# Graph part on unsplit fp32 operands, with a new order of loads and units

## The diff under test

The graph part's operands stay fp32 and unsplit: the adjacency, the normalised x, both graph weights and the intermediates yz and h1. Each product is one fp32 matmul where it was three fp32r ones; only the small bias product v, with the row sums, stays fp32r, and it now follows w. The second bias is added on VectorE in the step that moves z out of PSUM (before: a matmul b). Only the graph part's result is split into hin_hi and hin_lo. The adjacency is the second load, x comes in four pieces, Wg0 alone ahead of the other graph weights. The seven LSTM weight remainders (lw) move from GpSimd to VectorE; those of the expert weights (ew) stay on GpSimd. The copy of the even tokens on GpSimd is split in two, each of which waits for its own half of the states. The expert layer's buffers hm have storage of their own. The order of units is new on all engines. The function fill, the ScalarE path J/ev and the list HI_ON_SCALAR are added and not used by the orders.

```diff
 ORDER = {
     "PE":
-        "warm y0 rs y1 v0 w0 v1 b0 v2 w1 b1 z0 y3 z1 y2 v3 w3 b3 a0 a1 w2 z3 X10 b2 z2 a3 X00 a2 X30 X20 X40 X41 "
-        "Et0 X50 H41 X51 Ex0 H51 El0 Ew00 Ew01 X60 Eo0 X61 Et1 Eb00 Eb01 H61 Eb02 Ex1 X62 El1 Eb03 H62 Eq00 Eo1 "
...
+        "warm y0 rs y1 w0 w1 v0 v1 y3 z0 y2 w3 z1 v3 a0 z3 a1 a3 w2 v2 X10 X30 z2 X00 a2 X20 X40 X50 Et0 X41 H41 X51 "
+        "Ex0 H51 El0 Ew01 Ew00 X60 Eo0 X61 Et1 Eb00 H61 Eb01 X62 Ex1 Eb02 Eb03 El1 H62 Eq00 Eo1 Eq01 Eb10 Eb11 X63 "
...
     "ACT":
-        "table adj lh0 gw lh1 sums y0 lw0 y1 w0 lh3 w1 lw1 z0 lh2 y3 lw2 lw3 z1 y2 w3 lw4 lw5 a1 w2 z3 a0 lw6 G10 "
-        "z2 a3 T10 G00 a2 T00 G30 G20 T30 G40 T20 T40 ew0 ew1 eb G50 T50 G41 Ex0 T41 G51 T51 ew2 G60 T60 Eo0 Em00 "
...
+        "table loads bg0 sums y0 y1 lw0 lw1 w0 w1 lw2 lw3 y3 lw4 lw5 w3 y2 a0 lw6 a1 a3 w2 ew0 G10 G30 T10 G00 a2 T00 "
+        "T30 ew1 G20 T20 G40 T40 G50 eb T50 G41 Ex0 T41 G51 T51 G60 T60 Eo0 Em00 G61 Em01 T61 Ex1 Em02 ew2 ew3 Em03 "
...
     "DVE":
-        "ls0 ls1 ln0 ls2 ll0 ln1 ls3 ll1 gb sums y0 ln3 y1 w0 ll3 ln2 w1 ll2 z0 y3 z1 y2 w3 a1 eb0 z3 w2 eb1 a0 "
-        "C10 eb2 z2 a3 K10 C00 L10 a2 K00 L00 C30 eb3 C20 K30 eb4 C40 K20 L30 L20 K40 Es0 L40 C50 En0 K50 C41 L50 "
...
+        "ls0 ln0 ls1 ls2 ln1 ls3 gb ln2 sums ln3 z0 lw1 lw3 z1 lw2 lw5 z3 lw0 a1 lw4 a3 eb0 lw6 eb1 a0 C10 z2 eb2 C30 "
+        "K10 C00 L10 a2 K00 L00 K30 C20 L30 eb3 K20 L20 eb4 C40 Es0 K40 C50 L40 En0 K50 C41 L50 Ex0 K41 Ep0 C51 Eg0 "
...
     "Pool":
-        "const lp0 lp1 adj gbias gw lp3 lp2 lw0 lw1 lw2 lw3 lw4 lw5 mask e11 lw6 e13 e10 e12 e20 even p0 ew0 ew1 e30 "
-        "e23 e21 e22 e31 p1 ew2 ew3 e4 p2 p3",
+        "const mask lp0 lp1 gbias lp2 lp3 ew0 e11 e13 e10 e12 e20 ev0 p0 ev1 e30 e23 e21 e22 e31 p1 ew1 ew2 ew3 e4 p2 "
+        "p3",
 }
@@ sync
-            for n, j in enumerate((slice(0, KT), slice(KT, 2 * KT), slice(2 * KT, TILES))):
-                sp.dma_start(x_nat[:, j, :], x_v[:, j, :]).then_inc(x_loaded[n], 16)
-                if n == 1:
+            for u in range(GB):
+                j = slice(u * KT, u * KT + KT)
+                sp.dma_start(x_nat[:, j, :], x_v[:, j, :]).then_inc(x_loaded[u], 16)
+                if u == 0:
                     sp.dma_start(adj_raw[:, :], adjT_d).then_inc(adj_loaded, 16)
-            sp.dma_start(gw_raw[:, :], gnn_w_d).then_inc(gw_loaded, 16)
+                elif u == 1:
+                    sp.dma_start(gw_raw[:, 0:P], gnn_w_d[:, 0:P]).then_inc(wg0_loaded, 16)
+            sp.dma_start(gw_raw[:, P:3 * P], gnn_w_d[:, P:3 * P]).then_inc(gw_loaded, 16)
@@ tensor
+            def adjacency(o, src):
+
+                for k in range(KT):
+                    mm = nc.tensor.matmul(o, src(k), adj_raw[:, k * T:k * T + T], start=(k == 0), stop=(k == KT - 1))
+                return mm
...
                 if kind == "y":
-                    pe.wait_ge(adj_hi_made, 1)
-                    pe.wait_ge(xn_hi_made[b], 1)
-                    mm = adjacency(even, lambda k: xn_hi[:, b * KT + k, :], lambda k: xn_lo[:, b * KT + k, :], (xn_lo_made[b], 1))
+                    pe.wait_ge(adj_loaded, 16)
+                    pe.wait_ge(xn_made[b], 1)
+                    mm = adjacency(even, lambda k: xn[:, b * KT + k, :])
...
                 elif kind == "w":
-                    pe.wait_ge(gw_lo_made, 1)
+                    pe.wait_ge(wg0_loaded, 16)
                     pe.wait_ge(gnn_hi[b], 1)
-                    nc.tensor.matmul(odd, gw_hi[:, 0:P], yz_hi[:, b, :], start=False, stop=False)
-                    nc.tensor.matmul(odd, gw_lo[:, 0:P], yz_hi[:, b, :], start=False, stop=False)
-                    pe.wait_ge(gnn_lo[b], 1)
-                    mm = nc.tensor.matmul(odd, gw_hi[:, 0:P], yz_lo[:, b, :], start=False, stop=True)
+                    nc.tensor.matmul(odd, gw_raw[:, 0:P], yz[:, b, :], start=True, stop=False)
+                    return
...
                 elif kind == "z":
+                    pe.wait_ge(gw_loaded, 16)
                     pe.wait_ge(gnn_hi[b], 2)
...
+                        mm = nc.tensor.matmul(even[:, j * P:j * P + P], h1[:, b, j * P:j * P + P], gw_raw[:, P:2 * P], start=True, stop=True)
+                else:
+                    pe.wait_ge(gnn_lo[b], 1)
+                    mm = adjacency(odd, lambda k: yz[:, b, k * P:k * P + P])
@@ scalar
+                if name == "loads":
+                    nc.scalar.dma_start(bg1_all[:, :], gnn_w_d[0:1, 3 * P:4 * P].to_broadcast([P, P])).then_inc(bg1_loaded, 16)
...
-                if kind in "wa":
-                    dst = (h1_hi if kind == "w" else hin_hi)[:, b, :]
-                    nc.scalar.activation(dst, src, ACT.Relu).then_inc(gnn_hi[b], 1)
-                else:
-                    hi_of(yz_hi[:, b, :], src).then_inc(gnn_hi[b], 1)
+                if kind == "y":
+                    nc.scalar.copy(yz[:, b, :], src).then_inc(gnn_hi[b], 1)
+                elif kind == "w":
+                    nc.scalar.activation(h1[:, b, :], src, ACT.Relu).then_inc(gnn_hi[b], 1)
+                else:
+                    nc.scalar.activation(hin_hi[:, b, :], src, ACT.Relu).then_inc(gnn_hi[b], 1)
@@ vector
+                elif kind == "lw":
+
+                    dve.wait_ge(lw_hi_made, u + 1)
+                    lo_of(lw_lo[:, u, :], lw_raw[:, u, :], lw_hi[:, u, :]).then_inc(lw_lo_made[u], 1)
...
+                if kind == "z":
+                    dve.wait_ge(gnn_ready[b], 3)
+                    dve.wait_ge(bg1_loaded, 16)
+                    by_tile = lambda v: v.rearrange("p (j h) -> p j h", j=KT)
+                    nc.vector.tensor_tensor(by_tile(yz[:, b, :]), by_tile(bank[2 * b][:, 0:T]), bg1_all[:, :].unsqueeze(1).to_broadcast([P, KT, P]),
+                                            ALU.add).then_inc(gnn_lo[b], 1)
```

More of the change, by code:

```diff
@@ L58 @@
 WIDEST = T // 3 * GB
+HI_ON_SCALAR = []
 def batches(k):
@@ L203, in gnn_lstm_moe @@
         ident16 = sb("ident16", [P, P], BF16)
-        ones_r = sb("ones_r", [P, P], F32R)
+        ones = sb("ones", [P, P])
         ones16 = sb("ones16", [3 * E, P], BF16)
@@ L214, in gnn_lstm_moe @@
         adj_raw = sb("adj_raw", [P, KT * T])
-        gw_raw = sb("gw_raw", [P, 4 * P])
+        gw_raw = sb("gw_raw", [P, 3 * P])
         lb_raw = sb("lb_raw", [P, 2, 4 * MP])
         eb_raw = sb("eb_raw", [3 * E, HE + P + E])
-        adj_hi, adj_lo = hi_lo("adj", [P, KT * T])
-        gw_hi, gw_lo = sb("gw_hi", [P, 4 * P], F32R), sb("gw_lo", [P, 2 * P], F32R)
+        bg0_rows = sb("bg0_rows", [P, P], F32R)
+        bg1_all = sb("bg1_all", [P, P])
         lw_hi, lw_lo = hi_lo("lw", [P, 7, 4 * P])
@@ L236, in gnn_lstm_moe @@
         xn = sb("xn", [P, TILES, P])
-        xn_hi, xn_lo = hi_lo("xn", [P, TILES, P])
-        yz_hi, yz_lo = hi_lo("yz", [P, GB, T])
-        h1_hi, h1_lo = hi_lo("h1", [P, GB, T])
+        yz, h1 = sb("yz", [P, GB, T]), sb("h1", [P, GB, T])
         hin_hi, hin_lo = hi_lo("hin", [P, GB, T])
@@ L265, in gnn_lstm_moe @@
         ohT = sb("ohT", [4 * E, TOK], BF16)
-        hm_hi, hm_lo = ([t[:, b:b + 2, :].rearrange("p b t -> p (b t)") for t in ts for b in (0, 2)] for ts in ((yz_hi, h1_hi), (yz_lo, h1_lo)))
-        NHM = len(hm_hi)
+        NHM = 4
+        hm_hi, hm_lo = ([sb(f"hm_{part}{n}", [P, HALF], F32R) for n in range(NHM)] for part in ("hi", "lo"))
         out_sb = x_nat[:, :, :].rearrange("p j d -> p (j d)")
@@ L275, in gnn_lstm_moe @@
         row_ps = bank[7]
-        x_loaded = sems("x_loaded", 3)
-        adj_loaded, gw_loaded, lb_loaded = sem("adj_loaded"), sem("gw_loaded"), sem("lb_loaded")
+        x_loaded = sems("x_loaded", GB)
+        adj_loaded, wg0_loaded, gw_loaded, lb_loaded, bg1_loaded = (sem(n) for n in ("adj_loaded", "wg0_loaded", "gw_loaded", "lb_loaded", "bg1_loaded"))
         lw_loaded = sems("lw_loaded", 4)
@@ L283, in gnn_lstm_moe @@
         const_made = sem("const_made")
[L284 to L287, removed]
+        bg0_hi_made = sem("bg0_hi_made")
+        lw_hi_made, lw_lo_made = sem("lw_hi_made"), sems("lw_lo_made", len(LSTM_WEIGHTS))
+        ew_hi_made, ew_lo_made = sem("ew_hi_made"), sems("ew_lo_made", 4)
         gbias_made = sem("gbias_made")
@@ L292, in gnn_lstm_moe @@
         ln1_stat, ln1_moments, ln1_var, ln1_rstd = (sems(n, GB) for n in ("ln1_stat", "ln1_moments", "ln1_var", "ln1_rstd"))
-        xn_made, xn_hi_made, xn_lo_made = (sems(n, GB) for n in ("xn_made", "xn_hi_made", "xn_lo_made"))
+        xn_made = sems("xn_made", GB)
         gnn_ready, gnn_hi, gnn_lo = (sems(n, GB) for n in ("gnn_ready", "gnn_hi", "gnn_lo"))
@@ L306, in gnn_lstm_moe @@
         stored = sem("stored")
-        even_made = sem("even_made")
+        even_made = sems("even_made", 2)
         N_CONST = 12
@@ L335, in h_final, with h_of_step @@
             return [h_of_p3, h_of_p4][p - 3][:, :]
+        def h_of_step(k, i):
+            u, N = BUFFER[k], width(k, i)
+            if k < PAIR0:
+                return h_final(k, i), lambda v: as_tokens(v, k), hp_hi[:, k, :, :], hp_lo[:, k, :, :]
```

(115 more changed lines are left out.)

55 lines of the change are left out of this document (15 added, 40 removed), and 15 rows, old and new, of the table ORDER.

## The computation

```python
# x [32, 256, 128]; adj [256, 256]
h = layernorm(x)
h = relu(adj @ (h @ Wg0 + bg0))            # per batch
h = relu(adj @ (h @ Wg1 + bg1))
for p in range(1, 5):                      # LSTM over windows of p tokens, zero initial state
    nw = 256 // p
    last = lstm_last(Wih[p-1], Whh[p-1], bih[p-1], bhh[p-1], h[:, :nw*p].reshape(-1, p, 128))
    h[:, p-1 : nw*p : p] = last            # the last hidden state replaces the window's last token
x = x + h
xf = layernorm(x).reshape(-1, 128)
e = argmax(xf @ router_w.T + router_b)     # one of 32 experts for each token
x = x + relu(relu(xf @ W1[e] + b1[e]) @ W2[e] + b2[e])
```

## The kernel as it stood

| what | before |
|---|---|
| time, median of 3 | 101.07 us |
| the profiled execution | 100.94 us, span of the slowest core 99.2 us |
| spans of the eight cores | 97.2 to 99.2 us |
| PE busy | 88.0 us (89%), 619 matmuls |
| DVE busy | 72.9 us (74%) |
| ACT busy | 55.1 us (56%) |
| POOL busy | 37.6 us (38%) |
| chain that ended last | PE 59%, DVE 17%, DMA 6%, ACT 5%, POOL 4% |

### One profiled run, no edit

The page is one execution under the profiler, slowest core; times in us unless marked ns, Lnnn a source line. Parts: engine busy times, 40 slices in busy tenths (PEclk is TensorE's granted clock), DMA queues, the critical chain, the costliest instruction groups (busy, mean ns, idle before and its releaser), DMA issues.

```text
span 99.2 us, 1866 instructions; the slowest of 8 cores (97.2 to 99.2 us)
## 1 busy us (share of the span) xinstructions
PE 88.0 (89%) x619; PEld 80.1 (81%) x619; DVE 72.9 (74%) x197; ACT 55.1 (56%) x131; POOL 37.6 (38%) x68
## 2 busy tenths in 40 slices
PE   4954999999975998399899999999999999998980
PEld 1313989999956997289799999999999999897970
DVE  0527798849999939989178998979898686674830
ACT  5033559889979576163457748483826672503700
POOL 6475855996613999084008105134000000300000
PEclk9999999999997599855799999999999999999999
DMA  1999999400000000000000000000001001000101
GB/s 56 140 218 296 293 342 322 174 0 7 3 3 0 3 0 0 0 0 7 0 0 0 0 0 0 7 0 3 0 0 60 0 0 53 0 0 0 60 0 53
DMA packets 2425, 5.20 MB, mean 52 GB/s; under 512 B 400, under 2 KB 1264, under 8 KB 2288
## 3 DMA queue, kind: packets, MB, share of 16 engines
q1 hardware_dynamic: 2416, 5.09, 17.9%
HBM read 4.56 MB, written 0.52 MB: 51 GB/s over the span
## 4 chain that ended last, share of the span: by engine, by line
PE 59%; DVE 17%; DMA 6%; ACT 5%; POOL 4%; issue 4%; SPq 1%; POOLq 0%; DVEq 0%
PE bank L522 11%; PE bank L523 10%; PE bank L524 10%; DMA x_nat<-in_x_nat 6%; PE bank L753 4%; PE bank L676 3%; PE bank L681 3%; PE bank L677 3%; ACT gact L851 3%; DVE xn L920 2%; DVE hp_hi L1014 2%; PE bank L550 2%; PE bank L655 2%; PE bank L687 2%; DVE hf L1015 1%
## 5 line engine op out<-in xcount | busy, mean ns | idle before, releaser
L851 ACT ACTIVATE gact<-bank,gbias 128x256 f32<-128x256 f32 (+1 forms) x52 | 21.4, 490 | 10.9 <-PE bank L681 5.5
L434 POOL TENSOR_TENSOR x2T<-h_of_p,xT 128x64 f32<-128x64 f32 (+6 forms) x18 | 7.2, 430 | 12.2 <-DVE h_of_p L1015 12.2
L522 PE MATMUL bank<-xn2T_hi,ew_hi 128*128 128x256 f32 x32 | 11.8, 368 | 0.0
L407 POOL TENSOR_TENSOR ve<-mv,eps 128x2 f32<-128x2 f32 x8 | 1.9, 239 | 25.0 <-DVE mv L915 24.9
L414 POOL TENSOR_TENSOR lw_lo<-gact,lw_hi 128x512 fp32r<-128x512 f32 x7 | 8.9, 1289 | 2.3 <-ACT lw_hi L795 2.3
L523 PE MATMUL bank<-xn2T_hi,ew_lo 128*128 128x256 f32 x32 | 9.5, 298 | 0.0
L524 PE MATMUL bank<-xn2T_lo,ew_hi 128*128 128x256 f32 x32 | 9.5, 297 | 0.0
L857 ACT ACTIVATE tc<-cell 128x256 f32<-128x256 f32 (+1 forms) x15 | 6.4, 432 | 5.2 <-DVE cell L992 4.6
L676 PE MATMUL bank<-hs_hi,lw_hi 128*128 128x256 f32 (+1 forms) x28 | 7.7, 302 | 0.5 <-DVE hs_hi L1014 0.5
L906 DVE SCALAR_TENSOR_TENSOR h_lo<-bank,h_hi 128x512 fp32r<-128x512 f32 (+1 forms) x12 | 7.1, 594 | 1.0 <-ACT h_hi L871 0.9
L753 PE MATMUL bank<-ohT,b_sel 128*128 128x256 bf16 x32 | 7.8, 279 | 0.0
(11 more groups left out here) (172 smaller groups left out, 305.1 us busy)
## 6 DMA issues: line engine op xcount, KB each, us to landing
gact<-in_lstm_w SPq DMA_DIRECT2D x3, 512.0 KB, 9.1
ew_raw<-in_expert_w SPq DMA_DIRECT2D x1, 1040.0 KB, 13.1
xT<-in_xT SPq DMA_DIRECT2D x1, 512.0 KB, 10.6
out_x<-x_nat SPq DMA_DIRECT2D x4, 128.0 KB, 1.9
x_nat<-in_x_nat SPq DMA_DIRECT2D x2, 128.0 KB, 2.6
adj_raw<-in_adjT SPq DMA_DIRECT2D x1, 256.0 KB, 4.5
x_nat<-in_x_nat SPq DMA_DIRECT2D x1, 256.0 KB, 6.0
gw_raw<-in_gnn_w SPq DMA_DIRECT2D x1, 256.0 KB, 6.3
```

Source lines behind the costliest of these rows:

```text
L434: nc.gpsimd.tensor_tensor(view(x2T[:, at:at + n]), h, view(xT[:, at:at + n]), ALU.add)\
L522: nc.tensor.matmul(o, w_hi, r_hi, start=start, stop=False)
L851: nc.scalar.activation(gact[:, BUFFER[k], q, 0:N], gate_ps(k, i, q), ACT.Tanh if q == G_ else ACT.Sigmoid, bias=gbias[:, b:b + 1]).then_in ...
```

## Forecast, written ahead of the run

It took a TensorE, ScalarE and VectorE chain to bound the first third, VectorE from 24 us, full TensorE from 44; an earlier graph part gave 101.1 minus 2.7, 98.4 us, range 95.6 to 101.2.

## On the chip

Faster: a run takes 4.7% less time than it did.

The kernel after takes 96.36 us (96.13 to 96.94, four runs) against 101.34 us for the one before on the same chip (100.88 to 101.76): a ratio of 0.953, 95% interval 0.949 to 0.956, 5.0 us less where 2.7 had been forecast.

The account below looks back on a forecast made before the run.

Parts of the forecast that it names:

- one gain, of 2.7 us in the graph part: Graph part to first hidden states: an earlier, gapless start ends them 2 to 3 us earlier; 2.7 us taken off 101.1.
- Nearly all of it reaches the end; from 44 us TensorE is full and its work the same: Behind the first hidden states: TensorE full from 44 us with unchanged work, so nearly all the 2 to 3 us reaches the end.
- The start of the graph part near 6 us: First adjacency product y0: begins near 6 us, without gaps, 3 us before the present uninterrupted stretch.
- Unsplit products, 0.45 us each at full clock, so no saving on TensorE: Graph products on TensorE: one fp32 0.45 us against 0.36 for three split; 12 us in all against about 9.7.
- Twice that in the head: Start of the kernel, where a split pair takes 0.63 us instead of 0.40: each fp32 product costs twice 0.45 us.
- The forecast of 103 us: Slow pace through most of graph part (12 us becomes 20), remainders delay C10: end 103 us; slower by over 1%: 0.12.
- The first LSTM product (X10) near 19 us, the fourth X ended near 25: First LSTM products on TensorE: X10 starts near 19 us rather than 21, fourth X ends near 25 instead of 27.6.
- The first hidden states 2 to 3 us earlier: End of the first hidden states, 32.9 us before: should come 2 to 3 us earlier, VectorE's queue being unchanged from C10.
- VectorE's queue was said to be unchanged: VectorE from the first stream's cell step (C10) on: same queue as before, so the first hidden states end 2 to 3 us earlier.
- LSTM remainders on VectorE at 0.75 us each: Seven weight remainders of 512 columns added to VectorE, about 0.75 us each, 5 us, placed where it had pauses.

## Looking back

### Why the kernel became faster, and where the prediction was right and wrong

**The main cause of the outcome** (101.34 to 96.36 us) is the combination of an earlier graph part with an order behind it that keeps GpSimd's long fp32 operations away from VectorE's chain and TensorE out of long pauses. The new graph part alone does not give the gain: with it and the old order behind it the kernel took 101.08 us (0.999 of before, 0.9945 to 1.0036). With the kernel after and only the first two expert remainders (the subtractions that make the low part of the expert weights) moved back to their old place on GpSimd it took 98.69 us, so 2.3 of the 5.0 us were lost. In the kernel before, leaving those two remainders out brought 101.32 to 98.42 us. The other half, the new order on the old graph part, was not measured cleanly: in the run that tried it (102.39 us) the first remainder met a VectorE step of the first hidden states, which took 1.39 us.

The mechanism has two steps. Two expert remainders (128x512, two operands, 1.36 us each) on GpSimd stretched two VectorE steps of 0.42 us, hs_hi and hf, to 1.07 and 1.50 us, which held back the hs_lo that TensorE waited for (1.61 us). And behind that pause the granted clock fell from 1.00 to 0.50 on six of eight cores, for 3.4 us on one and 6.8 us on five. Filling the pauses with products of zeros kept it at 1.00 and took the kernel before from 101.32 to 99.60 us, with VectorE still stretched. The two overlap, since taking the collision away also shortens the fall.

The Trainium skill, on its page SBUF — State Buffer, section "SBUF: two separate sides", calls the port pair of VectorE and GpSimd "an exclusive lock, not a bandwidth split": a VectorE operation with two SBUF inputs waits while a GpSimd operation that reads SBUF holds it. The trace of the kernel before agrees: the two remainders end at 39.70 us and the stretched hf 0.28 us behind; with both at one column the same step took 0.42 us.

**The time of 96.36 us lay within the forecast range of 95.6 to 101.2 us, but in good part by luck:** the sum had one gain, of 2.7 us in the graph part, and the larger one lay behind it.

**"Nearly all of it reaches the end; from 44 us TensorE is full and its work the same": wrong, and this is the step that failed.** TensorE was full there but at half clock, 10 instructions in 2 us against 16, and the pause ahead of it was VectorE's. The time from the expert layer's first transpose to the end of a core's span was 64.2 to 66.7 us before and 63.3 to 63.4 after; on the slowest core this is 2.7 us, which were in no term of the sum. Nor does an earlier start reach the end by itself: with the old order behind it the first transpose was as early as after (29.6 to 30.8 us), and the end did not move. The place of the expert remainders, which the diff shows as a move of ew0 and ew1 in one list, was priced at nothing. The clock of 0.50 at 44 to 46 us was there to be read in the windows of before, and in the PEclk row of its page (5, 5 and 7 tenths in slices 18 to 20).

**The start of the graph part near 6 us: right.** It began at 5.97 us and ran without the pause for the remainder xn_lo, though later batches still waited for their normalised x (0.89 us for the second).

**Unsplit products, 0.45 us each at full clock, so no saving on TensorE: right.** They took 0.43 us where three split ones took 0.36 (the forecast had 0.45 for four passes of 0.12, which are 0.48). The Trainium skill, FP8 and Floating Point Precision, section "TensorE Precision Notes", has fp32 as four passes through the array. By that rule and the 0.12 us of one pass in the trace an estimate is 0.48 us; the trace agrees roughly, with 0.43.

**Twice that in the head: wrong.** The first unsplit products took 0.47 us each, with no long pause between them and the products of zeros at the start, where the old head had pauses of 1.01 and 1.25 us. The forecast of 103 us, in which the slow pace lasts through most of the graph part, has its condition here, and it did not occur: no core's clock fell in the profiled execution after. What the slow pace cost the old head is little: with zeros filled into its pauses and the clock kept up, the first transpose stood at 32.2 us against 32.3.

**The first LSTM product (X10) near 19 us, the fourth X ended near 25: half right, then missed.** X10 came at 18.5 to 20.3 us by core; before, at 18.8 to 21.1. The last product of the fourth ended at 25.9 to 27.4 us, before at 26.2 to 27.8. In the middle of the cores both came 0.9 us earlier, where 2 and 2.6 had been counted. On the slowest core ScalarE stood at an LSTM weight (lw1) ahead of the first layer's output (w0) until that weight's load had landed; the chain that ended last has it:

```profile
4.94 7.80 DMA gact<-in_lstm_w
...
12.77 0.62 ACT lw_hi L779
13.38 0.29 ACT h L825
```

**The first hidden states 2 to 3 us earlier: right in size, not in reason.** Their last remainder ended at 28.9 to 30.3 us after and at 31.1 to 32.9 before; on the slowest core 32.9 became 30.3. But the first stream's cell step (C10), from which VectorE's queue was said to be unchanged, came only 0.9 us earlier there (23.23 to 22.32). The queue behind it is not unchanged, as the diff shows: C30 and K30 are ahead of where they were. And an hp_hi step that took 1.47 us before, beside the seventh LSTM remainder on GpSimd, took 0.41 after. How the 1.7 us divide between the two was not measured.

**LSTM remainders on VectorE at 0.75 us each: right**, they took 0.68. Whether their move paid is not decided: with them back on GpSimd five executions took 96.08 to 101.07 us, and they stretched two steps of the layer norm from 0.60 to 1.54 us on a core that ended no later than after.

What stays open: how the 1.9 us of the head divide between the unsplit products, the new loads, the LSTM remainders' move and the order of the first streams, none of which was run alone; what it is worth that a small step of the expert layer's norm (rs) no longer stands behind both copies of the even tokens on GpSimd (36.09 us before, 32.73 after); and which units carry the last 2.7 us, between 99.05 us (new graph part and new places of GpSimd's work, old order elsewhere) and 96.36 us. In that run TensorE waited 1.24 us for the second expert remainder, which its old order wants sooner than the new place gives it, so a part of the 2.7 us belongs to the mixture and not to the order.

### What to carry to other kernels

Before counting what an earlier stage brings, look at what runs beside the next stage on the other engines. A step of 0.42 us that shows 1.0 or 1.5 us in the timeline has a partner on GpSimd, and moving that partner can be worth more than removing work (2.3 us here for one edit in one list). Read the granted clock of a full TensorE before calling its time fixed, look for the pause ahead of the fall, and count one VectorE delay twice, as the wait and as the clock that can fall behind it. Moving a GpSimd operation can also make a new wait: put where another VectorE step ran, one of these remainders stretched that step to 1.39 us, and put behind the place where TensorE's order wanted it, another held TensorE up for 1.24 us. An earlier stage can meet new partners: the same head gained 1.9 us at its end and nothing at the kernel's.

### What the runs showed that was not expected

- Work added to TensorE made the kernel faster: 16 products of zeros, 101.32 to 99.60 us.
- The clock behind a pause did not follow from the pause's length alone: with the two expert remainders moved back in the new order the pause was 2.04 us and the clock fell on two cores of eight in the profiled execution; in the kernel before it was 1.61 us and the clock fell behind it on six.
- The slowest core of the kernel before had its products 0.21 us apart from 9.8 to 13.9 us, where at full clock it is 0.12, while the granted clock of those windows stood at 1.00; five other cores of the same execution showed 0.50 between 10 and 12 us. In that head, the distance between products told the pace more surely than the recorded clock.
